# Attention in a graph network with experts: two heads at a time on the two row halves of TensorE

**Profile.** How to read it: one execution, slowest core, us unless ns; L and a number is a source line. 1 busy time by engine, 2 the same in 40 slices (tenths; PEclk the granted TensorE clock), 3 DMA queues, 4 the chain that set the end, 5 groups by cost and what they waited for, 6 DMA issues and landing times. The chain is left out here.

```text
span 1734.7 us, 23836 instructions
## 1 busy us (share of the span) xinstructions
PE 1520.1 (88%) x7617; PEld 944.7 (54%) x7618; DVE 855.8 (49%) x1741; ACT 536.6 (31%) x1271; POOL 267.6 (15%) x355
## 2 busy tenths in 40 slices
PE   0478888989999999999998859999988999667987
PEld 0247776445545555555555556666663555465652
DVE  4629997555246666666665632222225001442331
ACT  0137775011225555555553211111116001121111
POOL 4004443000000000000000212222225000002215
PEclk9989999999999999999999959999999999857998
DMA  5000000002000000000003249999974000162336
GB/s 142 0 1 1 0 0 24 1 0 73 24 1 1 1 1 1 1 1 1 1 1 107 57 115 320 328 326 319 321 245 119 0 0 0 52 227 62 127 102 178
DMA packets 93977, 142.34 MB, mean 82 GB/s; under 512 B 13205, under 2 KB 50475, under 8 KB 93783
## 3 DMA queue, kind: packets, MB, share of 16 engines
q1 hardware_dynamic: 69655, 98.12, 18.5%
q0 software_dynamic: 14976, 26.81, 5.5%
q10 hardware_dynamic: 9280, 16.52, 2.8%
HBM read 115.09 MB, written 26.29 MB: 81 GB/s over the span
## 5 line engine op out<-in xcount | busy, mean ns | idle before, releaser
L737 PE MATMUL ps<-b_r 64*125 64x417 f32 x480 | 227.7, 560 | 1.6 <-PEq L650 0.9
L835 DVE COPY b_r<-ps 125x500 f32<-125x500 f32 (+1 forms) x240 | 138.0, 590 | 92.6 <-PE ps L753 92.6
L1062 PEld LDWEIGHTS ps<-b_r 128*128 128x128 f32 x1024 | 127.7, 196 | 34.4 <-issue 32.8
L815 DVE TENSOR_REDUCE b_row_max<-ps 125x1 f32<-125x1251 f32 x80 | 116.8, 1460 | 45.4 <-PE ps L737 45.4
L1062 PE MATMUL ps<-b_r 128*128 128x78 f32 x1024 | 125.6, 277 | 1.2 <-DVE b_r L1123 1.2
L1071 PE MATMUL ps<-b_r 128*78 128x512 f32 x256 | 122.0, 600 | 0.0
L445 ACT ACTIVATE b_r<-b_r 125x125 f32<-125x125 f32 x330 | 107.7, 389 | 45.4 <-DVE b_r L400 45.3
L473 PE MATMUL ps<-b_r 125*125 125x160 f32 x660 | 120.6, 320 | 0.0
L966 POOL TENSOR_TENSOR b_x<-b_x,b_r 125x512 f32<-125x512 f32 x10 | 12.7, 1267 | 678.2 <-DVE b_r L917 678.2
L753 PEld LDWEIGHTS ps<-b_ident,b_r 125*125 125x125 f32 x540 | 70.8, 187 | 85.1 <-issue 52.7
L806 ACT ACTIVATE b_r<-b_r,b_total 125x1250 f32<-125x1250 f32 x54 | 72.2, 1337 | 129.9 <-DVE b_total L825 129.9
(11 more groups left out here) (248 smaller groups left out, 2278.0 us busy)
## 6 DMA issues: line engine op xcount, KB each, us to landing
b_r<-L_ffn_w SPq DMA_DIRECT2D x128, 512.0 KB, 10.5
y<-b_r ACTq DMA_DIRECT2D x64, 156.0 KB
b_r<-L_ffn_W SPq DMA_DIRECT2D x2, 4096.0 KB, 20.0
y<-b_r ACTq DMA_DIRECT2D x24, 256.0 KB, 2.4
rows<-b_r SPq DMA_DIRECT2D x2, 2400.0 KB
b_x<-x SPq DMA_DIRECT2D x1, 2400.0 KB
out<-b_x SPq DMA_DIRECT2D x10, 240.0 KB
y<-b_r SPq DMA_DIRECT2D x1, 2048.0 KB, 11.3
```

The source lines that it names most:

```text
L737: last = pe.matmul(T.ps[:P, 3 * (n % 2) + c, 0:CW], T.qt[b:b + DH, m, t * P:(t + 1) * P], T.kt[b:b + DH, m, starts[c]:starts[c] + CW], sta ...
L815: link(dve.tensor_reduce(T.row_max[:, n % 4:n % 4 + 1], T.ps[:P, s:s + 3, 0:CW], AX.XY, ALU.max))
L835: dve.tensor_copy(T.probs_t[:, n % 4, t0 * P:(t0 + k) * P], T.ps[:P, TURNED[g], 0:k * P])\
L1062: last = pe.matmul(T.ps[:, 2 + r % 2, f * CAP:(f + 1) * CAP], T.ew1[r % WS][:, k, f * 128:(f + 1) * 128], T.ex_t[:, r % 2, k, :], start=(k ...
```

**Timings so far.**

| what | us |
|---|---|
| time, median of 3 runs (lowest to highest) | 1735.75 (1734.81 to 1742.01) |
| span of the profiled execution | 1734.7 |
| PE busy in the span | 1520.1 (88%) |
| DVE busy | 855.8 (49%) |
| ACT busy | 536.6 (31%) |
| first scores of attention start | 464.60 |
| value projection starts, busy | 467.67, 34.60 |
| last output copy of attention starts | 938.96 |
| PE, DVE, ACT busy in the 40 us from 700 to 740 | 40.00, 27.77, 22.24 |

**Computes.**

```python
def _L0_ffn_ref(x, ln1_g, ln1_b, wq, wk, wv, wo, ln2_g, ln2_b, wr, w1, b1, w2, b2):
    ...
    B, S, H = x.shape            # 1, 1250, 512
    NH = NUM_HEADS               # 8
    dh = H // NH                 # 64
    x1 = layernorm(x, ln1_g, ln1_b)
    q = (x1 @ wq).reshape(B, S, NH, dh)
    k = (x1 @ wk).reshape(B, S, NH, dh)
    v = (x1 @ wv).reshape(B, S, NH, dh)
    scores = jnp.einsum('bqhd,bkhd->bhqk', q, k) * dh ** (-0.5)
    p = jax.nn.softmax(scores, axis=-1)
    attn_out = jnp.einsum('bhqk,bkhd->bqhd', p, v).reshape(B, S, H) @ wo
    x = x + attn_out
    x2 = layernorm(x, ln2_g, ln2_b).reshape(B * S, H)
    ...

x = x + _L0_gnn_ref(_layernorm(x, axis=-1), L0_gnn_W, src, dst, edge_weight)
x = x + _L0_ffn_ref(_layernorm(x, axis=-1)[None], L0_ffn_ln1_g, ...)[0]
x = x + _L1_gnn_ref(_layernorm(x, axis=-1), edge_index, L1_gnn_W_l, ...)
x = x + _L1_ffn_ref(_layernorm(x, axis=-1)[None], L1_ffn_Wr, ...)[0]
```

**Modification.** Attention now takes 40 steps, each one pair of heads and one tile of queries. The six score matmuls of a step alternate between the heads, so between the two row halves, and fill banks 0 to 5. Each head has one exponential over three banks (1251 elements; the last is a pad of -3e38). Probabilities are transposed as they are, without division; the reciprocals of both sums are spread over 64 columns each, transposed as well, and multiplied into the values' output. Banks 6 and 7 are used in turn by five groups of four transposes, the values of the pair before, and the transposed reciprocals; ScalarE and VectorE share the copies. The value projection follows the key projection in the stage before. The second layer norm's gain and shift are loaded after attention, since a buffer of probabilities takes their place.

Of the attention function only the lines of the new version are shown, without the ones removed; those stand in the code above.

```diff
-            for i, v in enumerate((A.L0_ffn_ln1_g, A.L0_ffn_ln1_b, A.L0_ffn_ln2_g, A.L0_ffn_ln2_b)):
+            for i, v in enumerate((A.L0_ffn_ln1_g, A.L0_ffn_ln1_b)):
...
-            dve.wait_ge(S.affine_loaded, 64)
+            dve.wait_ge(S.affine_loaded, 32)
...
+            pe.wait_ge(S.wv_loaded, 16)
+            for t in range(NT):
+                if t < 5:
+                    pe.wait_ge(S.proj_copied, j + t - 4)
+                else:
+                    pe.wait_ge(S.v_copied, t - 4)
+                for k in range(KD):
+                    last = pe.matmul(T.ps[:P, (j + t) % 5, :], T.feats[:, k, t * P:(t + 1) * P], T.w_v[:, k, :],
+                                     start=(k == 0), stop=(k == KD - 1))
+                last.then_inc(S.v_done, 1)
...
+            for t in range(NT):
+                dve.wait_ge(S.v_done, t + 1)
+                dve.tensor_copy(T.v[:, t, :], T.ps[:P, (2 * KD * len(CHUNKS) + t) % 5, :]).then_inc(S.v_copied, 1)
...
+    steps = [(m, t) for m in range(KD) for t in range(NT)]
     CW = CHUNKS[0][1]
+    TURNS_OF = (((0, 0), (0, 1), (0, 2), (0, 3)), ((0, 4), (0, 5), (0, 6), (0, 7)), ((0, 8), (0, 9), (1, 8), (1, 9)),
+                ((1, 0), (1, 1), (1, 2), (1, 3)), ((1, 4), (1, 5), (1, 6), (1, 7)))
+    ON_ACT = (0, 1, 3)
+    VALUES, INVERSE = 5, 6
+    def kept(n):
+        return 0 <= n < len(steps)
+    uses = []
+    for n in range(len(steps) + 2):
+        uses += [(g, n - 1) for g in (0, 1) if kept(n - 1)]
+        uses += [(VALUES, n - 2)] if kept(n - 2) else []
+        uses += [(g, n - 1) for g in (2, 3, 4, INVERSE) if kept(n - 1)]
+    place_of = {u: i for i, u in enumerate(uses)}
+    by_act = [u for u in uses if u[0] in ON_ACT or u[0] == INVERSE]
+    by_dve = [u for u in uses if u not in by_act]
+    act_count = {u: i + 1 for i, u in enumerate(by_act)}
+    dve_count = {u: i + 1 for i, u in enumerate(by_dve)}
+    def bank_of(use):
+        return 6 + place_of[use] % 2
+    def wait_emptied(engine, use):
+        if use in act_count:
+            engine.wait_ge(S.act_emptied, act_count[use])
+        else:
+            engine.wait_ge(S.dve_emptied, dve_count[use])
+    def wait_filled(engine, use):
+        engine.wait_ge(S.bank_filled, place_of[use] + 1)
     with nc.Block() as block:
...
         @block.tensor
         def _(pe):
+            def scores(n):
+                m, t = steps[n]
+                if n == 0:
+                    pe.wait_ge(S.pads_ready, 2)
+                else:
+                    pe.wait_ge(S.exp_done, 2 * n)
+                for c, (c0, width) in enumerate(CHUNKS):
+                    for h in range(2):
+                        b = DH * h
+                        last = pe.matmul(T.ps[:P, 3 * h + c, 0:width], T.qt[b:b + DH, m, t * P:(t + 1) * P],
+                                         T.kt[b:b + DH, m, c0:c0 + width], start=True, stop=True)
+                        if c == len(CHUNKS) - 1:
+                            last.then_inc(S.scores_done, 1)
+            def take_bank(use):
+                if place_of[use] >= 2:
+                    wait_emptied(pe, uses[place_of[use] - 2])
             def turn(n, g):
+                take_bank((g, n))
+                pe.wait_ge(S.exp_done, 2 * n + (1 if g < 2 else 2))
+                for i, (h, t) in enumerate(TURNS_OF[g]):
+                    last = pe.transpose(T.ps[:P, bank_of((g, n)), i * P:(i + 1) * P],
+                                        T.probs[2 * (n % 2) + h][:, t * P:(t + 1) * P], T.ident[:P, :P])
+                last.then_inc(S.bank_filled, 1)
+            def turn_inverse(n):
+                take_bank((INVERSE, n))
+                pe.wait_ge(S.inverse_ready, n + 1)
+                pe.transpose(T.ps[:, bank_of((INVERSE, n)), 0:P],
+                             T.inverse_rows[:, n % 2, :], T.ident[:P, :P])\
+                  .then_inc(S.bank_filled, 1)
+            def values(n):
+                m, _ = steps[n]
+                take_bank((VALUES, n))
+                wait_emptied(pe, (3, n))
+                wait_emptied(pe, (4, n))
                 for k in range(NT):
+                    for h in range(2):
+                        b = DH * h
+                        last = pe.matmul(T.ps[b:b + DH, bank_of((VALUES, n)), 0:P], T.v[:, k, m * 128 + b:m * 128 + b + DH],
+                                         T.probs_t[:, n % 2, h, k * P:(k + 1) * P],
                                          start=(k == 0), stop=(k == NT - 1))
+                last.then_inc(S.bank_filled, 1)
+            for n in range(len(steps) + 2):
+                if kept(n):
+                    scores(n)
+                if kept(n - 1):
+                    turn(n - 1, 0)
+                    turn(n - 1, 1)
+                if kept(n - 2):
+                    values(n - 2)
+                if kept(n - 1):
+                    for g in (2, 3, 4):
+                        turn(n - 1, g)
+                    turn_inverse(n - 1)
+        def empty_turned(engine, copy, n, g, emptied):
+            wait_filled(engine, (g, n))
+            bank = T.ps[:P, bank_of((g, n)), 0:4 * P]
+            if g == 2:
+                copy(T.probs_t[:, n % 2, :, 8 * P:N], bank.rearrange("k (h c) -> k h c", h=2)).then_inc(emptied, 1)
+            else:
+                h, t = TURNS_OF[g][0]
+                copy(T.probs_t[:, n % 2, h, t * P:(t + 4) * P], bank).then_inc(emptied, 1)
         @block.scalar
         def _(act):
+            def copy(out, in_):
+                return act.activation(out, in_, ACT.Copy)
+            def exponentials(n, h):
+                act.wait_ge(S.max_ready, 2 * n + h + 1)
+                if n >= 2:
+                    wait_filled(act, (2 if h == 0 else 4, n - 2))
+                    act.wait_ge(S.inverse_ready, n - 1)
+                slot = 2 * (n % 2) + h
+                act.activation(T.probs[slot].rearrange("q (c k) -> q c k", c=3), T.ps[:P, 3 * h:3 * h + 3, 0:CW],
+                               ACT.Exp, bias=T.neg_max[:, slot:slot + 1], scale=SCALE,
+                               accum_out=T.sums2[:, n % 2, h:h + 1]).then_inc(S.exp_done, 1)
+            def empty_inverse(n):
+                wait_filled(act, (INVERSE, n))
+                if n >= 2:
+                    wait_emptied(act, (VALUES, n - 2))
+                copy(T.inverse_t[:, n % 2, :], T.ps[:, bank_of((INVERSE, n)), 0:P]).then_inc(S.act_emptied, 1)
+            for n in range(len(steps) + 2):
+                if kept(n - 1):
+                    empty_turned(act, copy, n - 1, 0, S.act_emptied)
+                    empty_turned(act, copy, n - 1, 1, S.act_emptied)
+                if kept(n):
+                    exponentials(n, 0)
+                    exponentials(n, 1)
+                if kept(n - 1):
+                    empty_turned(act, copy, n - 1, 3, S.act_emptied)
+                    empty_inverse(n - 1)
         @block.vector
         def _(dve):
             link = Chain(dve, S.dve_chain, T.dve_at)
+            def maximum(n, h):
+                slot = 2 * (n % 2) + h
+                dve.wait_ge(S.scores_done, 2 * n + h + 1)
+                link(dve.tensor_reduce(T.row_max[:, slot:slot + 1], T.ps[:P, 3 * h:3 * h + 3, 0:CW], AX.XY, ALU.max))
+                dve.tensor_scalar(T.neg_max[:, slot:slot + 1], T.row_max[:, slot:slot + 1], -SCALE, None, ALU.mult)\
                    .then_inc(S.max_ready, 1)
             def inverse(n):
+                dve.wait_ge(S.exp_done, 2 * n + 2)
                 if n >= 2:
+                    wait_filled(dve, (INVERSE, n - 2))
+                link(dve.reciprocal(T.total2[:, n % 2, :], T.sums2[:, n % 2, :]))
+                dve.tensor_copy(T.inverse_rows[:, n % 2, :].rearrange("q (h d) -> q h d", h=2),
+                                T.total2[:, n % 2, :].unsqueeze(2).to_broadcast([P, 2, DH])).then_inc(S.inverse_ready, 1)
+            def output(n):
+                m, t = steps[n]
+                wait_filled(dve, (VALUES, n))
+                wait_emptied(dve, (INVERSE, n))
+                dve.tensor_tensor(T.ot[:, m, t * P:(t + 1) * P], T.ps[:, bank_of((VALUES, n)), 0:P], T.inverse_t[:, n % 2, :],
+                                  ALU.mult).then_inc(S.dve_emptied, 1)
+            for h in range(2):
+                dve.memset(T.ps[:P, 3 * h + 2, CW - 1:CW], -3.0e38).then_inc(S.pads_ready, 1)
+            for n in range(len(steps) + 2):
+                if kept(n - 1):
                     inverse(n - 1)
+                if kept(n):
+                    maximum(n, 0)
+                    maximum(n, 1)
+                if kept(n - 2):
+                    output(n - 2)
+                if kept(n - 1):
+                    empty_turned(dve, dve.tensor_copy, n - 1, 2, S.dve_emptied)
+                    empty_turned(dve, dve.tensor_copy, n - 1, 4, S.dve_emptied)
...
                 added(t)
+                if t == 0:
+                    dve.wait_ge(S.affine_loaded, 64)
...
+            for i, v in enumerate((A.L0_ffn_ln2_g, A.L0_ffn_ln2_b)):
```

(48 more changed lines are left out.)

**Forecast.** TensorE (8.1 us a pair) and the ring (7.1) were near each other; bank order gave about 8.5 instead of 10.9. Forty pairs save 96 us, net about 88 after small costs: 1648 us, 1622 to 1685 in 8 of 10 cases.

**Outcome.** Change in run time: -5.6%.

| | before | after |
|---|---|---|
| time, median (lowest to highest) | 1737.8 (1734.81 to 1742.01), 4 runs | 1640.88 (1635.8 to 1642.03), 4 runs |
| ratio, 95% interval | | 0.9437 (0.9414 to 0.946) |
| span of the profiled execution | 1734.7 | 1640.0 |
| up to the first of value projection and scores | 464.60 | 454.14 |
| from there to the end of the last output of attention | 474.65 | 373.94 |

The forecast was 1648 us. The three stretches add up to the change of the span: -10.5, -100.7 and +16.5 us give -94.7. So attention gave more than the whole gain; what comes before it was shorter in this trace, and what comes after it 16.5 us longer. Each stretch is read from one profiled execution of each kernel.

The account below looks back on a forecast made before the run.

Parts of the forecast that it names:

- the overlap of score matmuls on the two row halves: Attention scores: six matmuls alternating between the row halves take about 2.3 us a pair instead of 5.4.
- the forecast's way to a slower kernel: Attention: halves do not overlap, scores keep 5.4 us, about 11.6 us a pair, 1765 us; chance of slower 0.06.
- two banks and two engines in a fixed order: Attention: transposes and values share two banks emptied by two engines; following that order gives about 8.5 us a pair.
- the normalising pass: ScalarE in attention: the pass over the probabilities goes, but it did not bind; no saving counted.
- The ring: Attention: next scores wait for both exponentials; scores 2.3, maxima and handovers 3.4, second exponential 1.4, about 7.1 us a pair.
- The start and end of the pipeline: Attention: the deeper start and end of the pipeline cost a few us.
- the layer-norm load: After attention: the layer-norm vectors, now loaded there, cost another 1 or 2 us.
- the 436 us: Old attention, first scores after the value projection (503.05) to 938.96: 40 pairs of heads, 10.9 us a pair.
- The value projection costs the same elsewhere: Value projection, moved out of attention: costs the same in its new place.

**Why the prediction was right, and where its terms were off.**

**The main cause is the overlap of score matmuls on the two row halves.** With both heads put on one half and nothing else changed, the new kernel took 1724.35 us against 1640.88, so 83 of the 97 us hang on it. The forecast took it from the trace before, where six matmuls that changed halves once took 3.14 us and three on one half 2.36, and priced six alternating ones at 2.3 us instead of 5.4. They took 2.37, and were followed 2.30 after their start by the next work. But not all of the step from 5.4 to 2.3 is overlap. In the old order, one score matmul between transposes, each took 0.89 us to the start of the next work, 5.4 for six; six in a row on one half took 4.39. So about 1.0 us of the 3.1 comes from no longer mixing them with transposes, and 2.1 from the two halves. This also prices the forecast's way to a slower kernel, in which the halves would not overlap: it kept the 5.4 us and said 11.6 us a pair and 1765 us; with all scores on one half a pair took 10.27 and the kernel 1724.35, still no slower than before.

**The copies had to be shared for it to pay in full.** Alternation alone, in the old staging with all copies on VectorE, gave 1681.07 us: 56 of 97. The new kernel with all its copies on VectorE took 1680.17, 39 us more than with three of five on ScalarE. In both, TensorE stood 1.25 us a pair until VectorE came from a maximum to the copy; with the copies shared that wait is 0.24. These amounts overlap and do not add up: the new staging with all scores on one half gave 13 us (1724.35 against 1736.9 for the kernel before in the same series of runs), alternation in the old staging 56, and 28 of the 97 came only with both. The forecast reckoned with two banks and two engines in a fixed order and put the pair at about 8.5 us; it took 8.19. The Trainium skill, TensorEngine Tiling (Array Packing), section PSUM Bottleneck, warns that copies out of PSUM may become the limit after TensorE is sped up four times by tiling, and advises both ScalarE and VectorE for them; here the six scores went only from 4.46 to 2.37 us, and sharing the copies was still worth these 39 us.

**That the normalising pass did not bind was right.** Without it, and nothing else changed, the old kernel took 1738.46 us, ratio 1.0003 (0.998 to 1.0026). With TensorE without a gap in the old attention, 9 us less of ScalarE in 40 moved nothing. The two kernels with alternating scores and all copies on VectorE are level too, 1681.07 us with the pass and 1680.17 without it.

**The ring did not bind either, as forecast.** The ring is the wait of a pair's scores, in the same six banks, for both exponentials of the pair before. From the first score to the end of the second exponential it took 7.0 us, forecast as 7.1; TensorE's order took 8.19. It shows only where there is nothing else to do: after the first step's scores TensorE idled 4.72 us, and the next six scores took 4.53 instead of 2.37. The start and end of the pipeline, forecast as a few us, cost 11: 338.2 us from the first score to the last output, less 40 x 8.19.

**The step that failed is the layer-norm load, sized at 1 or 2 us; it cost about 6.5.** The two broadcast loads went in front of the router's weights in the request queue, and the wait of the stage's first matmul for those weights grew from 2.85 to 9.31 us. With the weights requested first it was 2.94, and the stretch from attention to the router's table 77.8 instead of 84.3 us. In the kernel before that stretch was 72.9. The remaining 4.9 us are no cost that the change is shown to bring. Nearly all of it lies in the 48 small matmuls of the last router group, here in the kernel before, in the kernel before without the normalising pass, in the kernel after, and in the new kernel with all copies on VectorE:

```profile
989.70 5.35 PE L863 MATMUL ps<-b_w_a,b_r 128*125 128x64 f32 x48
```

```profile
987.20 9.94 PE L859 MATMUL ps<-b_w_a,b_r 128*125 128x64 f32 x48
```

```profile
885.13 10.18 PE L913 MATMUL ps<-b_w_a,b_r 128*125 128x64 f32 x48
```

```profile
930.62 5.35 PE L916 MATMUL ps<-b_w_a,b_r 128*125 128x64 f32 x48
```

The granted clock was 0.50 from 885 to 895 in the kernel after, and 1.00 from 986 to 996 in the kernel before. Both the fast and the slow form stand in kernels with the old attention and in kernels with the new one, and TensorE had waited 3.16 us shortly before the group in the kernel before and in the kernel after. What sets the clock there stays open. The 5 us more after the table (727.6 against 722.6) are no shown cost either: in the traces of all eight kernels, whose code behind the table is the same, that rest took between 719.4 and 729.4 us, and 729.4 was the kernel before without the normalising pass.

**The same move had a gain that the forecast left out.** In both kernels the first stage's conversion of edge indices starts about 0.5 us after the last transfer of that stage has been requested. Without the last two requests it started at 19.07 instead of 24.95, 5.9 us sooner. The timeline of the kernel before, where the two last broadcasts hold the stage, and then of the kernel after:

```profile
18.56 3.95 SPq L215 DMA_DIRECT2D b_affine<-L_ffn_ln_g  x1
22.55 1.85 SPq L215 DMA_DIRECT2D b_affine<-L_ffn_ln_b  x1
...
24.95 10.68 DVE L222 CAST b_r<-b_r 110x375 f32<-110x375 int32 x1 [23.67 <-PEq L179]
```

```profile
13.57 4.93 SPq L215 DMA_DIRECT2D b_affine<-L_ffn_ln_b  x1
...
19.07 10.68 DVE L222 CAST b_r<-b_r 110x375 f32<-110x375 int32 x1 [17.80 <-PEq L179]
```

The other 4.6 us before attention have no cause that was shown; with the new staging that point lay anywhere from 453.3 to 459.2 us in five traces, and with the old one from 462.0 to 464.6 in three.

**That the total was right within 8 us is partly luck: errors cancel.** Too small a gain was forecast for the pair (0.3 us, 12 in all), for the time before attention (10.5 in these traces) and for the first pair's scores (about 3: the 436 us that the forecast divided by 40 pairs leave out that pair's six score matmuls, which ran before the value projection). Against that stand costs forecast too low or not at all: a start and end of 11 us instead of a few, 6.5 us instead of 1 or 2 for the loads, and the 10 us above that have no shown cause.

**The value projection costs the same elsewhere, as forecast:** one piece of 34.49 us after, 34.60 before.

**What to carry to other kernels.**

Matmuls that each use 64 of the 128 rows can overlap if they lie on different halves: here, each into a bank of its own, six took 2.37 us alternating and 4.46 on one half. A trace in which work changes halves once already shows it. When TensorE gets faster, ask which engine empties its banks and what that engine is at when they fill, and share the copies before counting the gain. When a load moves to a later stage, ask which load it now stands in front of, and whether its old stage was waiting for it. Before a few us in one trace are put down to a change, look at the same stretch in kernels that do not differ there: here such stretches, with no edit to their own code, lay 5 to 10 us apart.

**What the runs showed of the hardware that was not expected.**

- Alternation is not needed for most of the overlap. With three matmuls on one half and then three on the other, six took 3.17 us, against 2.37 alternating and 4.46 on one half; the kernel took 1667.52 us. The kernel before had it in its trace: its first six, three and three, took 3.14 us. The weight loads show it: on one half they came one every 0.35 us, in series seven came in 0.99 us. The Trainium skill, TensorE: Matmul & The Clock Gate, section The mechanism, says that weight loads for a row group not in use are pulled ahead of matmuls in flight; these rows agree.
- A score matmul alone between transposes cost more than one in a row of its kind: 0.89 us from its start to that of the next work, against 4.39 / 6 = 0.73 for six in a row on one half.
- An idle stretch also cost clock. After TensorE's 4.72 us of waiting in the second step the granted clock was 0.50, the 1.2 GHz level, and the six scores took 4.53 us instead of 2.37. The stretch from 497 to 500 of the kernel after, with the granted clock as the third number from the end:

```profile
497.00:500.00 3.00, 3.00 (x10) 1.56 (x12) 0.33 (x2) 0.00 (x0) 0.00 (x0) 0.50 0.00 0
```
